# One layout in DRAM for the score rows, head sums two groups at a time, and new step orders in a fused attention kernel

### Which function is being tuned?

```python
x = x + hash_attention(layernorm(x))   # 16 heads of 8 channels, q = k; a pair of tokens of unlike hash bits gets -10000
x = x + ffn(layernorm(x))              # token shift, r = sigmoid(xr W_r), out = r * (square(relu(xk W_k)) W_v)
x = x + causal_attention(layernorm(x)) # one head of 128 channels, softmax
x = x + ffn(layernorm(x))              # the same weights again
# layernorm: (x - mean) / sqrt(var + 1e-5)
```

### What was edited?

Six things are edited. The head sums, their emptying, turning and combining are done for two groups of heads (a whole bank of 512 columns) at a time, 8 times in place of 16. Of the nine pieces of score rows three are still made by select products and shuffles; the others (two groups of batch 0, all four of batch 1) are read from DRAM, k16 and q16 both, from a layout that holds hi, hi, lo, lo, hi for each head. Epsilon enters as a third group of sums in the statistics, so the separate addition is gone. The square behind the relu is done by VectorE in place of ScalarE. The lists of steps are written out for each engine, GpSimd included. In them batch 1 is normalized, projected and hashed at other places than before, and the order of most other steps differs too.

```diff
-SLOTS = {"pre_sel 2": 0, "pre_n2 0": 0, "pre_v 0": 1.2, "pre_bits 0": 3.5, "pre_sel 3": 3.1, "pre_sel 4": 4.3, "fold": 18.4,
-         "pre_norm 2": 13.5, "pre_xn 2": 15.2, "pre_turn 2": 14.1, "pre_proj 2": 19.3, "pre_sq 2": 20.4, "pre_sel 5": 23.4,
...
+UNITS = [(0, 0, 2, ()), (0, 2, 2, ()), (1, 0, 2, ()), (1, 2, 2, ())]
+GROUPS = [(i, qs) for i in range(4) for qs in ((0, 1), (2, 3))]
+
...
+TENSOR_ORDER = """
+pre_norm:0 pre_norm:1 pre_xn:0 pre_turn:0 pre_xn:1 pre_turn:1 pre_proj:0 pre_proj:1 pre_sel:0 pre_sel:1 pre_sel:2
+pair:0.0 pair:0.1 pre_n2:0 pair:1.0 pair:1.1 pre_len:0 pre_v:0 pair:2.0 pair:2.1 pre_turn:2 pair:3.0 pair:3.1 pv:0.0
+pv:0.1 pair:4.0 pair:4.1 pre_proj:2 pair:5.0 pv:1.0 pv:1.1 pv:2.0 pair:5.1 pair:6.0 pv:2.1 pv:3.0 pv:3.1 pv:4.0 pair:6.1
+pair:7.0 pv:4.1 pv:5.0 pv:5.1 store:0 pair:7.1 store:1 comb:0 pair:8.0 pv:6.0 pair:8.1 pv:6.1 pv:7.0 pv:7.1 store:2
+pair:9.0 pair:9.1 pre_n2:1 pair:10.0 evac:0 pair:10.1 evac:1 pre_v:1 comb:1 pair:11.0 pair:11.1 pv:8.0 pv:8.1 pv:9.0
+pair:12.0 pair:12.1 pv:9.1 pv:10.0 pv:10.1 pair:13.0 f_turn:F1.0 pre_len:1 pv:11.0 pair:13.1 pair:14.0 f_k:F1.0 f_r:F1.0
+pair:14.1 pair:15.0 pv:11.1 pv:12.0 pv:12.1 pair:15.1 pv:13.0 pv:13.1 pair:16.0 pair:16.1 evac:2 f_v:F1.0 comb:2
...
+pair:30.1 f_r:F1.2 c_pv:0.1 f_v:F1.2 pair:31.0 pair:31.1 pv:28.0 pv:28.1 pv:29.0 pv:29.1 pv:30.0 pv:30.1 pv:31.0 pv:31.1
+c_turn:1 c_turn:2 comb:7 c_k:1 c_k:2 c_q:1 evac:7 c_v:1 c_q:2 c_score:1.2 c_v:2 c_score:1.3 f_turn:F1.3 f_turn:F2.0
+c_score:2.0 c_score:2.1 f_turn:F1.4 c_pturn:1.2 f_k:F1.3 f_r:F1.3 f_k:F1.4 f_r:F1.4 f_v:F1.3 c_pturn:1.3 c_pv:1.2
+f_v:F1.4 c_pturn:2.0 f_k:F2.0 c_pv:1.3 c_turn:3 c_pturn:2.1 f_r:F2.0 store:4 c_k:3 c_q:3 c_turn:4 c_pv:2.0 c_score:3.2
+c_k:4 c_q:4 c_pv:2.1 c_v:3 f_turn:F2.1 c_score:4.3 c_pturn:3.2 f_v:F2.0 c_v:4 c_pv:3.2 c_pturn:4.3 f_k:F2.1 f_turn:F2.2
+f_r:F2.1 c_pv:4.3 f_k:F2.2 f_turn:F2.3 f_r:F2.2 f_v:F2.1 f_turn:F2.4 f_k:F2.3 f_v:F2.2 f_k:F2.4 f_r:F2.3 f_v:F2.3
...
+VECTOR_ORDER = """
+pre_norm:0 pre_norm:1 pre_xn:0 pre_turn:0 pre_xn:1 hash_weights pre_turn:1 hash_sums pre_proj:0 pre_proj:1 pre_sel:0
+pre_norm:2 pre_sel:1 pre_n2:0 pre_xn:2 pre_len:0 pre_sel:2 pre_v:0 pre_bits:0 pre_turn:2 evac:0 comb:0 comb_total:0
+pre_proj:2 comb_rec:0 evac:1 comb_ctx:0 pre_n2:1 pre_v:1 comb_add:0 comb:1 comb_total:1 comb_rec:1 comb_ctx:1 comb_add:1
+f_norm:F1.0 f_aggr:F1.0 f_xn:F1.0 fold pre_len:1 pre_bits:1 f_sq:F1.0 evac:2 f_v:F1.0 comb:2 comb_total:2 f_add:F1.0
+comb_rec:2 c_norm:0 evac:3 comb_ctx:2 c_aggr:0 c_xn:0 comb_add:2 evac:4 comb:3 comb_total:3 comb_rec:3 comb_ctx:3
+comb_add:3 comb:4 comb_total:4 f_norm:F1.1 c_k:0 comb_rec:4 comb_ctx:4 f_aggr:F1.1 f_xn:F1.1 c_score:0.0 evac:5
+comb_add:4 c_score:0.1 c_pturn:0.0 comb:5 f_turn:F1.1 comb_total:5 comb_rec:5 f_mix:F1.1 comb_ctx:5 comb_add:5
+f_norm:F1.2 f_aggr:F1.2 f_sq:F1.1 f_xn:F1.2 evac:6 f_v:F1.1 c_pturn:0.1 f_add:F1.1 comb:6 c_norm:1 c_pv:0.0 f_sq:F1.2
+comb_total:6 c_aggr:1 comb_rec:6 f_v:F1.2 c_xn:1 f_add:F1.2 c_norm:2 comb_ctx:6 c_aggr:2 c_pv:0.1 f_norm:F2.0 c_xn:2
...
+SELECTS = [(0, 0, 0, 2), (0, 0, 2, 2), (0, 1, 0, 4)]
+HI_AT, LO_AT = (0, 1, 4), (2, 3)
+FETCHED = [(0, 2), (0, 3)] + [(1, q) for q in range(NQ)]
...
-        stats = sb("stats", [P, 4, NB, T, 6])
+        stats = sb("stats", [P, 4, NB, T, 9])
...
+                    if (u.b, q) in FETCHED:
+                        pe.wait_ge(rows_loaded[q], 32 * sum(fq == q for fb, fq in FETCHED if fb <= u.b))
+                    else:
+                        pe.wait_ge(HA.k16_ready, selects_through(u.b, q, kt0 + u.keys_a_bank - 1))
+                        pe.wait_ge(HA.q16_ready, selects_through(u.b, q, u.ts.stop - 1))
...
+                    for t in range(plan.units[i].tiles):
+                        for j in range(len(qs)):
+                            at, of = (t * len(qs) + j) * P, j * plan.units[i].width + t * P
+                            last = nc.tensor.transpose(to[:, at:at + P], u_sb[:, g % 2, of:of + P], ident[:])
...
-                elif name == "f_sq":
-                    N, u = FFN[step[1]], plan.rest[step[2]]
-                    act.wait_ge(N.relu_ready, u.i + 1)
-                    nc.scalar.activation(act_k[:, u.b, u.cols], act_k[:, u.b, u.cols], ACT.Square).then_inc(N.act_ready, 1)
...
-                ch.inc(nc.vector.bn_aggr(mean_var[:, N.i, b, t, :], stats[:, N.i, b, t, :]))
-            ch.mark(N.name, "aggr", u)
-
-        def norm_var(ch, N, u, b, ts):
-            ch.sync_to(N.name, "aggr", u)
-            tiles = slice(ts.start, ts.stop)
-            nc.vector.tensor_scalar(var_eps[:, N.i, b, tiles], mean_var[:, N.i, b, tiles, 1], EPS, None, ALU.add).then_inc(N.stats_ready, 1)
+                last = nc.vector.bn_aggr(mean_var[:, N.i, b, t, :], stats[:, N.i, b, t, :])
+                if t != ts[-1]:
+                    ch.inc(last)
+            last.then_inc(N.stats_ready, 1)
...
+                    wide = len(qs) * plan.units[i].width
...
+                    if name == "comb":
+                        dve.wait_ge(HA.u_turned, g + 1)
+                        turned = bank_of(plan, step)[:, 0:k * u.width]
+                        each = turned.rearrange("p (t h c) -> p t h c", t=u.tiles, c=32)
+                        for n, other in ((0, VW - 1), (1, DH)):
+                            ch.inc(nc.vector.scalar_tensor_tensor(w_sel[:, 0:m, n].rearrange("p (t h) -> p t h", t=u.tiles), each[:, :, :, other], 0.0,
+                                                                  hq[:, u.b, n, u.tslice, heads], ALU.is_equal, ALU.max))
+                        ch.sync()
+                        flat = turned.rearrange("p (g c) -> p g c", c=32)[:, :, 0:VW]
+                        nc.vector.tensor_tensor(parts[:, 0:m], flat.rearrange("p g (n c) -> p g n c", n=2),
+                                                w_sel[:, 0:m, :].unsqueeze(3).broadcast_to((P, m, 2, DH + 1)), ALU.mult).then_inc(HA.u_read, 1)
...
+                elif name == "f_sq":
+                    N, u = FFN[step[1]], plan.rest[step[2]]
+                    dve.wait_ge(N.relu_ready, u.i + 1)
+                    kept = act_k[:, u.b, u.cols]
+                    nc.vector.tensor_tensor(kept, kept, kept, ALU.mult).then_inc(N.act_ready, 1)
...
+            def fetch(eng, b):
+
+                eng.wait_ge(HA.hi_ready, pieces_through(b))
+                for place in HI_AT:
+                    eng.dma_start(halves_dram[b, :, place], hi[:, b, :]).then_inc(HA.halves_stored, 16)
+                eng.wait_ge(HA.lo_ready, pieces_through(b))
+                for place in LO_AT:
+                    eng.dma_start(halves_dram[b, :, place], lo[:, b, :]).then_inc(HA.halves_stored, 16)
+                eng.wait_ge(HA.halves_stored, 16 * len(HI_AT + LO_AT) * (b + 1))
+                for q in (fq for fb, fq in FETCHED if fb == b):
+                    of_group = halves_dram[b, q * HQ:(q + 1) * HQ]
+                    if (b - 1, q) in FETCHED:
+                        eng.wait_ge(rows_loaded[q], 32)
+                    for rows, start in ((k16, 0), (q16, 1)):
+                        eng.dma_start(rows[:, b, q, :], of_group[:, start:start + 4].rearrange("h g i n -> h (g i) n")).then_inc(rows_loaded[q], 16)
+
             def store(eng, plan, order):
+                if plan is plans["bounded"]:
+                    for b in range(NB):
+                        fetch(eng, b)
...
+            groups = stats[:].rearrange("p n b t s -> p (n b t) s")
+            ch.inc(nc.vector.memset(groups[:, :, 6:8], 0.0))
+            ch.inc(nc.vector.memset(groups[:, :, 8:9], EPS * D))
```

More of the change, by code:

```diff
@@ new lines @@
+f_norm:F2.4 f_aggr:F2.4 f_sq:F2.1 f_xn:F2.4 f_sq:F2.2 f_v:F2.1 f_add:F2.1 f_sq:F2.3 f_v:F2.2 f_add:F2.2 f_sq:F2.4
+f_v:F2.3 f_add:F2.3 f_v:F2.4 f_add:F2.4
+"""
+SCALAR_ORDER = """
+pre_norm:0 pre_norm:1 pre_xn:0 pre_turn:0 pre_xn:1 pre_proj:0 pre_proj:1 pre_sq:0 pre_sel:0 pre_sel:1 pre_sq:1 pre_sel:2
+pair:0.0 pair:0.1 pair:1.0 pair:1.1 pre_v:0 pair:2.0 pair:2.1 pair:3.0 pair:3.1 pair:4.0 pair:4.1 pair:5.0 pre_proj:2
+pair:5.1 pair:6.0 pair:6.1 pair:7.0 pair:7.1 pair:8.0 pair:8.1 pre_sq:2 pair:9.0 pair:9.1 pair:10.0 pair:10.1 pair:11.0
@@ new lines, with quads, steps_of @@
+pre_bits:1 v_bias:1 c_norm:0 f_norm:F1.1 f_norm:F1.2 c_xn:0 c_norm:1 c_xn:1 c_norm:2 f_norm:F2.0 f_norm:F1.3 f_norm:F1.4
+c_xn:2 c_norm:3 c_norm:4 f_norm:F2.1 c_xn:3 f_norm:F2.2 c_xn:4 f_norm:F2.3 f_norm:F2.4
+"""
+def quads():
+    return [(i, q, kt) for i, (_, _, tiles, _) in enumerate(UNITS) for q in range(NQ) for kt in range(0, 4, 4 // tiles)]
+def steps_of(text):
+    steps = []
+    for word in text.split():
+        name, _, rest = word.partition(":")
+        steps.append((name,) + tuple(int(x) if x.isdigit() else x for x in rest.split(".") if x))
+    return steps
@@ L151, with __init__ @@
              "f_v": 1, "c_turn": 1, "c_q": 1, "c_k": 1, "c_v": 1, "c_score": 1, "c_pturn": 1, "c_pv": 1}
-    def __init__(self, units, rest, timed, work_banks, vector_shift={}, scalar_shift={}):
```

(136 more changed lines are left out.)

148 lines of the change are left out of this document (47 added, 101 removed), and 20 rows, old and new, of tables (REST, SCALAR_SHIFT, SLOTS, VECTOR_SHIFT).

### Where does the old version spend its time?

The page is one execution under the profiler, slowest core; times in us unless marked ns, Lnnn a source line. Parts: engine busy times, 40 slices in busy tenths (PEclk is TensorE's granted clock), DMA queues, the critical chain, the costliest instruction groups (busy, mean ns, idle before and its releaser), DMA issues.

```text
span 136.0 us, 3303 instructions; the slowest of 8 cores (131.3 to 136.0 us)
## 1 busy us (share of the span) xinstructions
PE 119.4 (88%) x1141; PEld 64.7 (48%) x1141; DVE 93.0 (68%) x388; ACT 94.0 (69%) x166; POOL 24.5 (18%) x39
## 2 busy tenths in 40 slices
PE   6869979899999979499899999989999699699980
PEld 2234522443335635243344545534575578477970
DVE  2865793786588359655966654688577998896750
ACT  3345896889996659336988999789782727558460
POOL 3460043200002003100521000025000331710300
PEclk9999977999999999757999999999999999999998
DMA  3970000000021300000000000000000000000111
GB/s 84 212 174 0 0 2 0 5 5 0 0 67 55 112 4 5 2 0 0 5 0 0 5 0 0 0 5 2 0 7 0 0 28 15 0 0 0 39 43 51
DMA packets 2676, 3.15 MB, mean 23 GB/s; under 512 B 352, under 2 KB 2144, under 8 KB 2656
## 3 DMA queue, kind: packets, MB, share of 16 engines
q1 hardware_dynamic: 2656, 2.91, 8.6%
HBM read 2.12 MB, written 0.79 MB: 21 GB/s over the span
## 4 chain that ended last, share of the span: by engine, by line
PE 47%; DVE 19%; ACT 11%; issue 8%; DMA 6%; SPq 4%; POOL 2%; DVEq 0%; ACTq 0%; POOLq 0%
PE banks L730 15%; ACT e_buf L903 8%; PE banks L712 7%; SPq L1330 3%; PE banks L822 3%; PE banks L741 3%; DVE xn L566 3%; PE banks L777 2%; PE banks L634 2%; DMA k<-halves_dram 2%; PE banks L789 2%; DMA x_all<-x 2%; DVE stats L959 2%; DMA halves_dram<-lo 2%; DVE neg_max L1212 1%
## 5 line engine op out<-in xcount | busy, mean ns | idle before, releaser
L903 ACT ACTIVATE e_buf<-banks 128x1024 f32<-128x1024 f32 x64 | 62.8, 1032 | 13.7 <-PE banks L712 13.4
L730 PE MATMUL banks<-e_buf,v_aug 128*32 128x256 f32 x512 | 36.7, 408 | 0.3 <-POOL v_aug L574 0.3
L559 POOL TENSOR_TENSOR rstd<-var_eps,minus_half 128x2 f32<-128x2 f32 (+2 forms) x18 | 12.1, 673 | 79.2 <-DVE var_eps L972 79.1
L712 PE MATMUL banks<-q,k 32*128 32x256 f16 x256 | 21.5, 281 | 2.4 <-ACT e_buf L903 2.0
L730 PEld LDWEIGHTS banks<-e_buf,v_aug 128*32 128x32 f32 x512 | 14.1, 113 | 13.5 <-issue 7.7
L712 PEld LDWEIGHTS banks<-q,k 32*128 32x128 f16 x256 | 6.6, 94 | 20.1 <-ACT e_buf L903 14.7
L1095 DVE COPY u_sb<-banks 128x256 f32<-128x256 f32 x16 | 6.8, 424 | 10.1 <-PE banks L730 9.9
L566 DVE TENSOR_SCALAR xn<-x_all,mean_var,rstd 128x128 f32<-128x128 f32 x32 | 10.2, 355 | 1.5 <-POOL rstd L559 1.4
L741 PE MATMUL banks<-ident,u_sb 128*128 128x128 f32 x32 | 6.9, 299 | 2.6 <-DVE u_sb L1095 2.6
L959 DVE BATCH_NORM_STATS2 stats<-x_all 128x6 f32<-128x128 f32 x32 | 7.8, 283 | 1.7 <-DMA x_all<-x 1.5
L634 PE MATMUL banks<-ident,xn 128*128 128x128 f32 x32 | 7.0, 292 | 1.7 <-DVE xn L566 1.6
(11 more groups left out here) (132 smaller groups left out, 201.6 us busy)
## 6 DMA issues: line engine op xcount, KB each, us to landing
k<-halves_dram SPq DMA_DIRECT2D x8, 64.0 KB, 2.4
rest_in<-w_rest SPq DMA_DIRECT2D x1, 448.0 KB, 6.9
out<-x_all SPq DMA_DIRECT2D x3, 128.0 KB, 1.9
attn_in<-w_attn SPq DMA_DIRECT2D x1, 277.0 KB, 3.7
x_all<-x SPq DMA_DIRECT2D x2, 128.0 KB, 2.6
select_in<-select SPq DMA_DIRECT2D x1, 256.0 KB, 4.2
x_all<-x SPq DMA_DIRECT2D x1, 256.0 KB, 5.7
halves_dram<-hi SPq DMA_DIRECT2D x1, 128.0 KB, 2.3
```

Source lines behind the costliest of these rows:

```text
L559: nc.gpsimd.tensor_tensor(rstd[:, N.i, b, tiles], var_eps[:, N.i, b, tiles], minus_half[:, 0:len(ts)], ALU.pow).then_inc(N.pow_ready, 1)
L712: last = nc.tensor.matmul(s_buf[pair][:, h, r * u.width:(r + 1) * u.width], k16[own, u.b, q, (kt0 + r) * P:(kt0 + r + 1) * P], q16[own, u. ...
L730: last = nc.tensor.matmul(to[32 * h:32 * h + 32, 0:u.width], v_aug[:, u.b, kt, q * HQ + h, :], e_buf[:, n % E_BUFS, h, r * u.width:(r + 1) ...
L903: nc.scalar.activation(e_buf[:, n % E_BUFS, 2 * pair:2 * pair + 2, :], s_buf[pair], ACT.Exp, scale=SCALE_A / SPLIT ** 2).then_inc(HA.exp_d ...
```

### What were the times without the change?

| what | before |
|---|---|
| time, median of 3 runs | 139.36 us (139.06 to 139.38) |
| span of the profiled execution (core 2, slowest) | 136.0 us |
| spans of the 8 cores | 131.3 to 136.0 us |
| busy TensorE / VectorE / ScalarE / GpSimd | 119.4 / 93.0 / 94.0 / 24.5 us |
| first and last start of an exponential (L903) | 14.1 and 100.3 us |
| 64 exponentials: busy, ScalarE idle before them for L712 | 62.8 us, 13.4 us |
| ten squares of the relu on ScalarE (L916) | 2.5 us (256 wide, 423 ns each) and 1.2 us (128 wide, 310 ns each) |
| evac of 256 columns by VectorE (L1095), x16 | 6.8 us, 424 ns each |
| epsilon step of VectorE (L972), x18 | 1.8 us + 0.9 us + 0.2 us |

### What did the forecast say?

From 14 to 101.3 us TensorE and ScalarE were taken to set the pace together, alternating score products and exponentials. Terms -5.4 - 3 + 2 = -6.4 us gave 133.0 us, range 129.0 to 137.0 us.

### Did it help?

Change in run time: -10.3%.

The changed kernel takes 123.99 us (median of 6 runs, 123.72 to 125.2) where the kernel before took 138.84 us in the same comparison: 0.897 of the time, with a 95% interval of 0.891 to 0.902. That is 14.9 us less; 133.0 us was forecast, and 129.0 was the lower end of the range.

What follows compares the result with a forecast made beforehand.

Steps and rivals of the forecast that it cites:

- the gain in the middle of the exponentials: Exponentials between 37 and 80 us: at 1.33 and 1.35 us each, save 3.0 and 2.4 us, together 5.4 us.
- The mechanism named for it: Between 37 and 56 us: batch 1's DRAM fetch, then shuffles ahead of its hash bits; earlier projection helps save 3.0 us.
- the low clock: Between 56 and 80 us: granted clock 0.86 behind the hole; at full clock this stretch would save 2.4 us.
- The lighter engines: VectorE some 5 us lighter net, ScalarE about 3.7 us: 3 us off the path, half of it in the tail.
- The tail: Behind the last pair, 34.7 us: transposes and projections of causal units 1 and 2 left there cost 2 us.
- The rows of batch 0 through DRAM: Risk at pair 4: rows arrive late, start grows 2 us; with tail 6 us longer, 141.9 us; chance of slower 0.09.

### Why was the prediction wrong?

The direction was right; the gain was 14.9 us where 6.4 us were forecast, and the time lies below the range.

**The term that failed: the gain in the middle of the exponentials.** It was put at 5.4 us, by the pace of the kernel's last exponentials (1.33 us each) as the best that the middle could reach. The 28 exponentials from the 21st to the 48th took 43.15 us before and 29.88 us after, 1.54 and 1.07 us each: 13.3 us. The pace taken as a floor was none: in the last 16 exponentials TensorE was busy 20.18 of 20.72 us, so their pace was their own work, 1.26 us of products to an exponential, and the middle of the new kernel has 1.07 us of them. The 13.3 us have three parts. TensorE's waits are 4.0 us of them (4.0 us before, 0.03 after). The granted clock, 0.92 before and 1.00 after, is some 3.5 us, an estimate (0.08 of 43.15 us). The other 5.8 us are, by difference, TensorE's work in this stretch: it holds 393 matmuls in place of 433, and the ten for the lengths of batch 1 (2.1 us) now stand ahead of it. Core 5 of the kernel before had the full clock throughout; its middle took 38.91 us, still 9.0 us more than after.

**The mechanism named for it was not the main one.** The forecast read the slow middle as the trip of batch 1's rows through DRAM and the shuffles behind it, and the gain as its earlier start. Preparing batch 1 earlier in the kernel before, with nothing else changed, took it from 138.8 to 142.2 us; there no row from DRAM was awaited, and TensorE still stood 2.75 us. The hole, the wait in which TensorE stands still, comes from the meeting of two lists. VectorE works some 4 us without a break on the hash bits of batch 1 (50.24 to 54.23 us in the kernel before), and in its list the emptying of a bank stands behind them and four combining steps. TensorE, which takes its steps in order, came to the transposes of that bank and waited 2.12 us. The rows have a share in this hole, which no run separates: VectorE had waited 1.8 us for them, and behind them stood one shuffle of 0.68 us, not several, ahead of the hash bits. How dear such a meeting is was measured in the kernel after: with this block put ahead of one normalizing TensorE stopped for 6.35 us, and the time went from 124.0 to 133.6 us.

So the main cause of the measured outcome is the new order of the steps in the lists, together with what it rests on (two groups to a bank, six pieces of rows from DRAM): with all four savings of work undone, the kernel that keeps the new lists takes 130.9 us (the middle of its two runs, 130.6 and 131.2), 7.9 us less than before, against 6.9 us for the four savings. The lead is 1.0 us, less than the 1.5 us that the runs of the kernel after spread. That the place of VectorE's block is the chief part of these 7.9 us is argued and not shown: in the old lists, putting the block behind one emptying took off 1.2 us, as the next emptying then came late and TensorE waited 2.30 us there. In the new lists TensorE also asks for an emptying half as often, and more rows come through DRAM; what either alone is worth was not measured.

**The clock makes a hole dearer, but gave nothing back as a whole.** That the low clock stood behind the hole was seen; its cost was folded into the 5.4 us. In the kernel before, the granted clock was 0.50 for 4.6 us after a stretch of 2.4 us in which TensorE was busy 0.28 us; in the kernel after with the block moved it was 0.53 for 5.0 us after 5.8 us with no product at all. At 0.50 of 2.4 GHz, the lower of its two levels, 16 value products took 1.94 us, where 16 at full clock in the kernel after took 1.07 us. In the Trainium skill, the page "TensorE: Matmul & The Clock Gate", section "What's actually happening", calls the slow clock the default state that activity releases, not a boost that is lost; these two stretches agree, with 1.2 GHz behind the hole and 2.4 GHz again later. The clock did not fall behind every hole: core 5 of the kernel before waited 1.68 us at the same transposes and kept 1.00; its span was 131.3 us, the slowest core's 136.0. And what the middle won the start lost: over the whole span of the slowest core the low clock took some 5.7 us before and 5.7 us after, an estimate from the mean clocks (0.042 of 136.0 us and 0.046 of 123.4 us).

**The lighter engines were under-counted.** 3 us were given to them, with VectorE taken as some 5 us lighter; it became 13.5 us lighter (93.0 and 79.5 us busy). Undoing all four savings in the kernel after cost 6.9 us: combining by halves alone 3.8 us, six shuffles alone 1.8 us. The squares and the epsilon are the rest, 1.3 us, by difference only and within the spread of the runs. Paired instructions pay because a part of each does not grow with its size: a sum of 72 elements took 229 ns, one of 144 elements 305 ns, which leaves 2 x 229 - 305 = 153 ns for an instruction without elements. The Trainium skill, in "VectorE: DVE Perf Modes", section "The TRN2 errata — SBUF-src ops pay a fixed extra latency per instruction", says that a single large tile pays such a cost once and many small tiles pay it each time; the trace agrees, with these 153 ns.

**The tail was given the wrong sign.** It was to grow by 0.5 us: 2 us for the projections left behind the last exponential, less half of the lighter work's 3 us. It went from 34.7 to 33.6 us. The savings bought this: with all four undone the tail was 35.6 us.

**What was not forecast at all** is a loss: the first 20 exponentials take 4.0 us longer than before (27.41 and 23.37 us), in a stretch whose granted clock is 0.81, where it was 0.93. Other cores separate the clock from the rest: cores 0, 3 and 5 of the kernel after have 0.93 there and take 24.9 to 25.0 us, so some 1.5 us is the changed steps and 2.5 us the clock. The stretch held batch 1's projection before too; new in it are the 20 matmuls for the lengths of both batches, 4.2 us of TensorE. The rows of batch 0 through DRAM, named as a risk, did no harm: no wait of TensorE or ScalarE in the stretch of exponentials ended with a DMA.

### What carries over to other kernels?

Where each engine runs a fixed list, look for the longest block that one engine does without a break, and for every step of the others that would ask for something behind it; one move in each of two lists cost 9.6 us here, with not one instruction more or less. When a hole is moved, check what it meets at its new place: two moves of the same block in the old lists, once with the steps that feed it and once with little else, gave +3.4 and -1.2 us. And do not take the pace of a neighbouring stretch as the best that a stretch can do: set its waits to nothing and its clock to full, and see what work is left. For the middle here that gives 43.15 - 4.0 - 3.5 = 35.7 us, an estimate; the 29.9 us measured need also the work that the new lists take out of it.

### What was not expected of the hardware?

In the kernel after, the clock stayed down long after TensorE was busy again. TensorE is busy 2.65 of the 4.5 us before 21.5 us, and then its granted clock is 0.55 for the 9.5 us up to 31 us, in which it is busy 9.47 us:

```profile
17.00:21.50 4.50, 2.65 (x21) 1.03 (x21) 4.13 (x18) 4.33 (x7) 1.02 (x2) 0.81 0.21 65
21.50:31.00 9.50, 9.47 (x86) 3.30 (x90) 0.77 (x2) 4.92 (x7) 0.70 (x1) 0.55 0.19 58
```

This loss now stands at the start and not in the middle; no run tried to remove it.

With the hash bits put ahead of one normalizing, VectorE's normalizing of a tile took 345 ns in the median, but 1298 ns once, while GpSimd added a bias to 512 columns beside it (51.37 to 52.63 us). About 1 us of the 6.35 us hole is that. In the hole of the kernel before, the first combining step behind the hash bits took 690 ns, where the same step took 230 ns at 43.72 us; GpSimd was multiplying values beside it (53.03 to 54.75 us). That GpSimd is the reason was not tested.
